# Taking the experts' second bias (b2) out of the expert products and adding it in a phase of its own, in two layers of a four-layer transformer stack on one core

**Profile.** The page is one execution under the profiler, slowest core; times in us unless marked ns, Lnnn a source line. Parts: engine busy times, 40 slices in busy tenths (PEclk is TensorE's granted clock), DMA queues, the critical chain, the costliest instruction groups (busy, mean ns, idle before and its releaser), DMA issues. The chain is left out here.

```text
span 2450.8 us, 34137 instructions
## 1 busy us (share of the span) xinstructions
PE 2078.2 (85%) x13331; PEld 1676.0 (68%) x13331; DVE 1348.9 (55%) x2555; ACT 978.6 (40%) x1938; POOL 253.0 (10%) x207
## 2 busy tenths in 40 slices
PE   6698789999799999999999886489956777885886
PEld 5388678888687888888888776378933554554554
DVE  2589555777576443444443213656546556454885
ACT  2143355555353444444444321035333354554222
POOL 1234200000000000000000002247720000000000
PEclk7699889999899999999999996689977867897989
DMA  2465322233112211111000000354363001000000
GB/s 78 164 191 143 64 69 69 70 103 103 36 35 73 49 35 35 35 52 35 26 9 1 10 4 2 127 173 118 69 141 102 2 19 35 18 18 36 1 9 26
DMA packets 111562, 146.02 MB, mean 60 GB/s; under 512 B 6744, under 2 KB 94727, under 8 KB 111144
## 3 DMA queue, kind: packets, MB, share of 16 engines
q1 hardware_dynamic: 101292, 130.00, 17.6%
q0 software_dynamic: 10112, 13.85, 3.3%
HBM read 121.85 MB, written 21.99 MB: 59 GB/s over the span
## 5 line engine op out<-in xcount | busy, mean ns | idle before, releaser
L1584 DVE TENSOR_TENSOR m_h_lo<-m_hf,m_h_hi 128x512 fp32r<-128x512 f32 x256 | 172.0, 689 | 358.6 <-ACT m_hf L1559 356.9
L1556 ACT ACTIVATE m_h_hi<-m_h_ps,m_bT 128x512 fp32r<-128x512 f32 x256 | 177.0, 691 | 367.3 <-PE m_h_ps L396 347.4
L1559 ACT ACTIVATE m_hf<-m_h_ps,m_bT 128x512 f32<-128x512 f32 x256 | 175.0, 684 | 0.0
L604 POOL DMA_INDIRECT token_sums<-e_y,slot_row x56 | 145.3, 2594 | 167.7 <-DVE e_y L712 155.6
L674 ACT ACTIVATE e_h_hi<-e_h_ps,e_b1T 128x320 fp32r<-128x320 f32 (+1 forms) x128 | 77.9, 609 | 176.3 <-PE e_h_ps L396 171.1
L1296 DVE TENSOR_TENSOR c_h_lo<-c_hf,c_h_hi 128x512 fp32r<-128x512 f32 x120 | 82.2, 687 | 74.2 <-ACT c_hf L1255 73.1
L736 DVE TENSOR_TENSOR e_h_lo<-e_hf,e_h_hi 128x320 fp32r<-128x320 f32 (+1 forms) x128 | 74.1, 588 | 85.6 <-ACT e_hf L677 84.1
L1823 POOL MEMSET n_bias<- 128x256 f32 x1 | 0.3, 312 | 1081.9 <-POOLq L59 1081.9
L1252 ACT ACTIVATE c_h_hi<-c_h_ps,c_b 128x512 fp32r<-128x512 f32 x88 | 61.7, 701 | 109.7 <-PE c_h_ps L396 109.1
L396 PE MATMUL m_y_ps<-m_h_hi,l_w_1hi 128*128 128x512 f32 x256 | 100.3, 392 | 3.4 <-issue 3.4
L396 PE MATMUL m_y_ps<-m_h_hi,l_w_0hi 128*128 128x512 f32 x256 | 99.7, 389 | 1.4 <-ACT m_gT L1570 1.4
(11 more groups left out here) (646 smaller groups left out, 5565.6 us busy)
## 6 DMA issues: line engine op xcount, KB each, us to landing
cT<-in_L_ffn_W_dram SPq DMA_DIRECT2D x30, 1024.0 KB, 5.5
res<-in_L_cond_ew_dram SPq DMA_DIRECT2D x22, 1024.0 KB, 5.5
cT<-in_L_ffn_w_dram SPq DMA_DIRECT2D x16, 1024.0 KB, 6.0
res<-gates_rows SPq DMA_DIRECT2D x8, 1024.0 KB, 15.3
l_mod<-modulation_rows SPq DMA_DIRECT2D x16, 512.0 KB, 6.8
token_rows<-d_tok SPq DMA_DIRECT2D x2, 2112.0 KB, 9.3
token_sums<-res SPq DMA_DIRECT2D x2, 2048.0 KB, 8.3
res<-token_sums SPq DMA_DIRECT2D x8, 512.0 KB, 5.5
```

The costliest lines, as they stand in the source:

```text
L604: pool.indirect_dma_start(out=sums, out_offset=bass.IndirectOffsetOnAxis(ap=st.slot_row[0:r, e, j:j + 1], axis=0), in_=y[0:r, e % 2, j, :] ...
L1556: act.activation(hs[0][:, f, :], h_ps[:, f % HB, :], ACT.Relu, bias=bT[:, at:at + 1])
L1559: act.activation(hf[:, f % HB, :], h_ps[:, f % HB, :], ACT.Relu, bias=bT[:, at:at + 1]).then_inc(act_done, 1)
L1584: dve.tensor_tensor(hs[1][:, f, :], hf[:, f % HB, :], hs[0][:, f, :].bitcast(F32), ALU.subtract).then_inc(h_ready, 1)
```

**Starting point.**

| what | value |
|---|---|
| median of 3 runs | 2453.47 us |
| the profiled execution, its time / its span | 2452.52 / 2450.8 us |
| TensorE, VectorE, ScalarE, GpSimd busy | 85%, 55%, 40%, 10% |
| mean granted clock of TensorE | 0.90 |
| layer 0: dispatch | 81.7 to 108.3 us |
| layer 0: entry of the experts phase to its first expert product | 108.3 to 124.0 us, 15.7 us |
| layer 2: one step of the search loop, with the turns of the residual (1510.58 to 1513.41 us) and without (1538.89 to 1541.72 us) | 2.83 and 2.83 us |
| layer 2: dispatch | 1557.5 to 1584.5 us |
| layer 2: entry of the experts phase to its first expert product | 1584.5 to 1603.2 us, 18.7 us |

**Task.**

```python
# for each expert e and each token t that it has
h[t] = gelu(x[t] @ w1[e] + b1[e])
y[t] += gate[t, e] * (h[t] @ w2[e] + b2[e])
# so that the part of the second bias is, over all experts,
y[t] += sum_e gate[t, e] * b2[e]          # (N, 8) @ (8, D)
```

**Modification.** The products with K of 2, the splitting of b2 and its load leave the experts phase; the first down product into each PSUM bank now starts the accumulation. A new phase `bias2_phase` stands between router and dispatch in both layers: it turns the gates of 16 tiles of 128 tokens, copies them to SBUF, multiplies each tile's 8x128 gates by the 8x256 b2 in float32, and adds the products to `st.res` on VectorE. In layer 2 the turns of the residual move from the search loop into this phase, ahead of each tile's product, and ScalarE copies them to `st.res`. The search loop of TensorE, unrolled before, becomes a loop of the engine.

```diff
...
-def routed_moe_phase(nc, sem, st, tag, rows, sums, slots, W1, b1, W2, b2, func, spares, res_in, later_weights=None):
+def routed_moe_phase(nc, sem, st, tag, rows, sums, slots, W1, b1, W2, func, spares, res_in, later_weights=None):
     names = ("b_in b_turned b_kept w1_hi w2_hi w1_split w2_split x_turned x_hi x_ready up_done act_done h_ready "
-             "y_done scaled b2_in b2_hi b2_lo b2_ready ones_set").split()
+             "y_done scaled").split()
     b_in, b_turned, b_kept, w1_hi, w2_hi, w1_split, w2_split, x_turned, x_hi, x_ready, up_done, act_done, h_ready, \
-        y_done, scaled, b2_in, b2_hi, b2_lo, b2_ready, ones_set = (sem(f"{tag}_{x}") for x in names)
+        y_done, scaled = (sem(f"{tag}_{x}") for x in names)
     w1_in, w2_in = ([sem(f"{tag}_{x}_in{i}") for i in range(2)] for x in ("w1", "w2"))
...
         b1T = sb("b1T", [P, E8 * FC])
-        b2_raw = (y[0:2, :, :, :].rearrange("p a j d -> p (a j d)") if 2 * J == E8 else sb("b2_raw", [2, E8 * D])[:, :])
-        b2_high = w1s[1][0][0:2, :, :].rearrange("p c f -> p (c f)")
-        b2_pair, two_ones = sb("b2_pair", [2, E8 * D], F32R), sb("two_ones", [2, P], F32R)
         w1_raw = [s[:, 0, :].rearrange("p (c f) -> p c f", c=KC) for s in spares]
...
         def _(sp):
-            sp.dma_start(b2_raw, b2.rearrange("e d -> (e d)").partition_broadcast(2)).then_inc(b2_in, 16)
             for e in range(E8):
...
                     pe.wait_ge(scaled, e * J)
-                else:
-                    pe.wait_ge(b2_ready, 1)
-                for j, (_, r) in enumerate(tiles):
-                    pe.matmul(y_ps[0:r, j // 2, j % 2, :], two_ones[:, 0:r], b2_pair[:, e * D:(e + 1) * D],
-                              start=(j % 2 == 0), stop=False, skip_group_check=True)
                 for f in range(FC):
                             last = pe.matmul(y_ps[0:r, j // 2, j % 2, :], hs[h][:, f, a:a + r], w2s[e % 2][w][:, f, :],
-                                             start=False, stop=(f == FC - 1 and i == 2),
+                                             start=(f == 0 and i == 0 and j % 2 == 0), stop=(f == FC - 1 and i == 2),
                                              skip_group_check=True)
...
             pieces = rounding.pieces(dve) if rounding else iter(())
-            dve.tensor_scalar(two_ones[:, :], st.ones[0:2, :], 1.0, None, ALU.mult).then_inc(ones_set, 1)
-            dve.wait_ge(b2_in, 16)
-            dve.tensor_copy(b2_high, b2_raw).then_inc(b2_hi, 1)
-            dve.wait_ge(b2_hi, 1)
-            dve.tensor_tensor(b2_pair[:, :], b2_raw, b2_high.bitcast(F32), ALU.subtract).then_inc(b2_lo, 1)
-            dve.wait_ge(b2_lo, 1)
-            dve.wait_ge(ones_set, 1)
-            dve.tensor_copy(b2_pair[0:1, :], b2_high[0:1, :].bitcast(F32)).then_inc(b2_ready, 1)
             w1_high(0)
...
-def l2_router_phase(nc, sem, st, srcT, accT, W):
+def l2_router_phase(nc, sem, st, srcT, W):
...
         t_ps = mem.enter_context(nc.psum_tensor("r2_t_ps", [P, 512], F32))
-        rows_ps = mem.enter_context(nc.psum_tensor("r2_rows_ps", [P, 3, 2, D], F32))
-        rows_turned, rows_kept = sem("r2_rows_turned"), sem("r2_rows_kept")
         c0, c1, c2, c3 = sem("r2_c0"), sem("r2_c1"), sem("r2_c2"), sem("r2_c3")
...
             pe.wait_ge(c2, 2 * NT)
-            for i in range(STEPS):
+            with pe.Fori(0, STEPS) as i:
                 pe.wait_ge(counted, i + 1)
                           stop=True).then_inc(total_made, 1)
-                if i < NT // 2:
-                    if i >= 3:
-                        pe.wait_ge(rows_kept, i - 2)
-                    for j in range(2):
-                        for c in range(KC):
-                            last = pe.transpose(rows_ps[:, i % 3, j, c * P:(c + 1) * P],
-                                                accT[:, c, (2 * i + j) * P:(2 * i + j + 1) * P], st.ident[:, :])
-                    last.then_inc(rows_turned, 1)
             pe.wait_ge(levelled, 1)
...
             act.activation(by_tile(sc[:, :, :]), r.g[:, :, :], ACT.Copy).then_inc(c3, 1)
-            for i in range(NT // 2):
-                act.wait_ge(rows_turned, i + 1)
-                act.activation(st.res[:, 2 * i:2 * i + 2, :], rows_ps[:, i % 3, :, :], ACT.Copy).then_inc(rows_kept, 1)
-            act.wait_ge(rows_kept, NT // 2)
...
             link(dve.tensor_tensor(st.gates[:, :, :], r.g[:, :, :], by_tile(st.mask[:, :, :]), ALU.mult))
+
+
+def bias2_phase(nc, sem, st, tag, gates, acc, b2s, accT=None):
+
+    in_, turned, kept = sem(tag + "_in"), sem(tag + "_turned"), sem(tag + "_kept")
+    made, moved, added = sem(tag + "_made"), sem(tag + "_moved"), sem(tag + "_added")
+    with nc.sbuf_tensor(tag + "_b2", [E8, D], F32) as b2, \
+            nc.sbuf_tensor(tag + "_gT", [E8, N], F32) as gT, \
+            nc.psum_tensor(tag + "_g_ps", [P, NB, BLK], F32) as g_ps, \
+            nc.psum_tensor(tag + "_y_ps", [P, 4, 2, D], F32) as y_ps, nc.Block() as block:
+
+        @block.sync
+        def _(sp):
+            sp.dma_start(b2[:, :], b2s).then_inc(in_, 16)
+
+        @block.tensor
+        def _(pe):
+            for t in range(NT):
+                pe.transpose(g_ps[0:E8, t // TPB, (t % TPB) * P:(t % TPB + 1) * P], gates[:, t, :],
+                             st.ident[:, :]).then_inc(turned, 1)
+            pe.wait_ge(in_, 16)
+            for t in range(NT):
+                if t >= 4:
+                    pe.wait_ge(added, t - 3)
+                if accT is not None:
+                    for c in range(KC):
+                        pe.transpose(y_ps[:, t % 4, 1, c * P:(c + 1) * P], accT[:, c, t * P:(t + 1) * P], st.ident[:, :])
+                pe.wait_ge(kept, t // TPB + 1)
+                pe.matmul(y_ps[:, t % 4, 0, :], gT[:, t * P:(t + 1) * P], b2[:, :], start=True, stop=True).then_inc(made, 1)
+
+        @block.scalar
+        def _(act):
+            for b in range(NB):
+                act.wait_ge(turned, (b + 1) * TPB)
+                act.activation(gT[:, b * BLK:(b + 1) * BLK], g_ps[0:E8, b, :], ACT.Copy).then_inc(kept, 1)
+            if accT is not None:
+                for t in range(NT):
+                    act.wait_ge(made, t + 1)
+                    act.activation(acc[:, t, :], y_ps[:, t % 4, 1, :], ACT.Copy).then_inc(moved, 1)
+
+        @block.vector
+        def _(dve):
+            for t in range(NT):
+                dve.wait_ge(made, t + 1)
+                if accT is not None:
+                    dve.wait_ge(moved, t + 1)
+                dve.tensor_tensor(acc[:, t, :], y_ps[:, t % 4, 0, :], acc[:, t, :], ALU.add).then_inc(added, 1)
+            dve.wait_ge(added, NT)
...
                         *w("L3_cond_", "w_ada", "b_ada"), ada_rows)
+        bias2_phase(nc, sem, st, "b20", st.gates, st.res, *w("L0_ffn_", "b2"))
         dispatch_phase(nc, sem, st, "d0", st.cT2, rows, sums)
-        routed_moe_phase(nc, sem, st, "e0", rows, sums, CAPACITY, *w("L0_ffn_", "w1", "b1", "w2", "b2"), ACT.Gelu, [st.cT, st.cT2], res_in[0],
+        routed_moe_phase(nc, sem, st, "e0", rows, sums, CAPACITY, *w("L0_ffn_", "w1", "b1", "w2"), ACT.Gelu, [st.cT, st.cT2], res_in[0],
                          [*w("L3_ffn_", "w_gate", "w_up", "w_down"), kept_gu, kept_dn])
...
         l2_cond_phase(nc, sem, st, st.cT, st.cT2, *w("L2_cond_", "Wx", "Wh", "b"))
-        l2_router_phase(nc, sem, st, st.cT2, st.cT, *w("L2_ffn_", "Wr"))
+        l2_router_phase(nc, sem, st, st.cT2, *w("L2_ffn_", "Wr"))
+        bias2_phase(nc, sem, st, "b23", st.gates, st.res, *w("L2_ffn_", "b2"), accT=st.cT)
         dispatch_phase(nc, sem, st, "d2", st.cT2, rows, sums)
-        routed_moe_phase(nc, sem, st, "e3", rows, sums, CHOSEN, *w("L2_ffn_", "W1", "b1", "W2", "b2"), ACT.Gelu, [st.cT, st.cT2], res_in[1])
+        routed_moe_phase(nc, sem, st, "e3", rows, sums, CHOSEN, *w("L2_ffn_", "W1", "b1", "W2"), ACT.Gelu, [st.cT, st.cT2], res_in[1])
         sem.layer_end()
         names = "w_q b_q w_k b_k w_v b_v w_o b_o w_f1 b_f1 w_f2 b_f2".split()
```

**Predicted.** The prediction took the new phases, alone between router and dispatch behind barriers, to add their whole length: +28 us, less 5.3 and 6.5 given back, made +16. It forecast 2470 us, between 2460 and 2484.

**After the run.** The kernel now needs 1.3% more time.

The kernel after takes 2481.4 us (median of 4 runs, 2478.63 to 2486.49) against 2452.99 us before (2452.27 to 2453.83): 28.4 us more. Eleven executions of it are on record in all, from 2478.63 to 2487.5 us with a median of 2485.1, so a median of four is good to some 4 us. The ratio of the times is 1.0128, 95% interval [1.0114, 1.0142], and it agrees with the eleven: by it the kernel is about 31 us slower. The profiled execution took 2481.35 us, its span is 2479.6 us against 2450.8.

What follows compares the result with a forecast made beforehand.

Steps and rivals of the forecast that it cites:

- The direction: Whole kernel: slower, with a chance of 0.92, against 0.05 for the same and 0.03 for faster.
- the frame: New phase between router and dispatch, nothing beside it: all its length added, +28 us, less 5.3 and 6.5 given back.
- The price of the new phases: Between router and dispatch: about 12 us in layer 0 and 16 in layer 2, +28 us.
- The forecast of +16: Whole kernel: 28 us added by the phases, less 5.3 and 6.5 us given back.
- the phases at full clock, 12 and 16 us: New phases of layers 0 and 2: full clock expected once the transposes are through, sixteen products taking 7 us.
- the low clock throughout: New phases, slow side: products at the low clock throughout would add 14 us more.
- The search loop gives nothing back: Layer 2 search loop: its step is 2.83 us with the transposes and without, so removing them gains nothing.
- The products with a K of 2: Experts phases: their removal gives 3.8 us in layer 2 and perhaps half of 2.9 in layer 0.
- The gathers come sooner without the splitting of b2: Head of the experts phases: gathered rows expected 4 us sooner in layer 2 and 2.5 in layer 0.
- All that was given back together: Experts phases of both layers: 5.3 us from the products with K of 2 and 6.5 from earlier gathered rows.

**Why the prediction was too low.**

The prediction gave 2470 us in a range of 2460 to 2484, that is 1.0067 times the kernel before; measured were 2481.4 us in the median of four executions, 2485.1 in that of all eleven, and a ratio of 1.0128 [1.0114, 1.0142]. The direction was right, and so was the frame, a stage whose whole length is added against a smaller sum that comes back. The price of the new phases was sized 20.6 us too low. Two things hid a part of it: the experts gave back 4.6 us more than predicted (16.4 against 11.8), and 3.4 us went in stretches that the change doesn't touch. The forecast of +16 and these three make the 28.8 us between the two traces; that 2481.4 lies inside the range at all is owed to the last two, and not to the price of the phases.

**The main cause of the slowdown.** The bias phase is a stage of its own between two barriers, with nothing beside it. It adds 15.4 us in layer 0 and 33.2 in layer 2, 48.6 us in all, and only about 16 us come back in the experts phases. Of those 48.6 us, 28 are the serial stages themselves and about 21 come from TensorE's products having a K of 8. With the same products padded with zeros to a K of 128, and nothing else changed but the two memsets that this needs, the phases took 11.6 and 16.4 us, and the kernel took 2460.3 us, 1.0026 [1.0014, 1.0037] times the kernel before.

**The step that failed: the phases at full clock, 12 and 16 us.** The prediction took sixteen products at 0.44 us each, with the full clock there once the gate transposes were through, and it took a tile's transposes and product to follow each other without a gap. Both were wrong for a K of 8.
- The clock. In layer 0 the granted clock rose to 0.94 after the gate transposes and then fell to 0.50, 1.2 GHz, while only products with a K of 8 ran; each took 0.85 us, where at full clock it takes 0.43. In layer 2 it was 0.50 throughout. With the transposes of the residual moved back into the search loop, sixteen such products ran back to back, TensorE busy for all of 14.00 us, and the clock was still 0.50. With K of 128 it was 1.00. The Trainium skill, "TensorE: Matmul & The Clock Gate", Part 1, describes the low state as the one of an idle engine and the high one as that of a busy engine; this trace doesn't bear that out for a K of 8, since there the engine was never idle and the clock was low.
- The pauses, a term that the prediction didn't have. In layer 2 TensorE changed between transposes with a K of 128 and a product with a K of 8 twice a tile, and stood 0.2 us ahead of the product and 0.3 us behind it, 8 us over sixteen tiles. Taking two tiles at a time halved the changes, and at the same low clock a pair took 3.04 us in place of 3.54. With K of 128 for both there were no pauses. The Trainium skill, "TensorEngine Tiling (Array Packing)", section Key Properties, says: "Changing tiling mode (not just tile) drains the TensorE". The 0.2 and 0.3 us measured at each change would agree with it if a change of K from 128 to 8 is one of that kind, which no run here shows.

With the two put right the sum comes out: 16 products at 0.85 us, 32 transposes at 0.21 and 32 pauses at 0.25 make 28.3 us, and the gate transposes, the last tile's copy and add and the barrier add 5. That is the 33.2 us of layer 2. The prediction had named the low clock throughout as the danger on the slow side, at 14 us for the products, and ended its range there; with the transposes and the pauses it was 21.

**The search loop gives nothing back: right.** From its first step's product to the gates it took 46.4 us before and 46.5 after. The transposes had been free there and cost 15 us behind the barrier: the layer 2 phase fell from 33.2 to 18.6 us when they were put back in the loop.

**The products with a K of 2: right on the path, too small.** The prediction had 3.8 us for layer 2 and 1.5 for layer 0, from the columns alone; 5.9 and 3.7 came back. A group of four cost 0.84 us in the one expert that was read, and not 0.48. The likely reason is that these too stand between products with a K of 128: in the kernel with two tiles taken at a time, a pair of products with a K of 8 at the full clock also took 0.2 us more than its passes need. No run tested it for a K of 2. Eight experts at 0.84 us would make 6.7 us for layer 2, and with b2 left out altogether its experts took 6.5 us less than before (200.0 against 206.5). In layer 0 the stretch is less steady: with b2 left out it took 166.5 us at a mean granted clock of 0.95, against 167.8 before (0.96) and 164.1 after (0.98). So part of the 3.7 us is the clock's, and how much is the products' stays open.

**The gathers come sooner without the splitting of b2: right.** Predicted were 2.5 and 4 us, measured 2.8 and 4.0. With the splitting alone put back into the kernel after, a gather's issue took 3.67 us again, and the first product came 3.1 us later in both layers; in layer 2 the last 0.9 us of the 4.0 are not accounted for. The Trainium skill, "SBUF — State Buffer", section "Who interferes with whom", has it that a GpSimd instruction waits in full while VectorE, in its faster mode of two ports, holds the pair that both share. The issue that ended 0.1 us behind VectorE's copy agrees, though no run shows the mode that VectorE was in.

**All that was given back together: about right.** The prediction had 11.8 us. The two traces have 16.4, and a kernel that leaves b2 out took 15.4 us less than the kernel before. The 4.6 us by which this was too small hid part of the 21 us by which the phases were.

What stays open: three stretches without any changed instruction differ from trace to trace by 2 to 8 us: the gates of layer 0 come at 77.6 to 80.5 us, the experts of layer 0 take 164.0 to 166.5 us in the kernels without the products with K of 2, and layer 3 takes 618 to 626. With the turns put back, and with b2 left out, the granted clock over part of the last two was lower than in the kernel after. The three kernels that keep TensorE's unrolled search loop (before, b2 left out, turns put back) have the three longest times in both, 166.4 us and more and 621 us and more, and the four in which it is a loop of the engine have 164.1 us and less and 619 us and less. That is one trace each, and no run changed the loop alone, so a share of the loop's form in this is neither shown nor ruled out. For this reason too the turns put back saved 8 to 12 us of time, where the phase itself shrank by 14.6.

**What to carry to other kernels.**

Work that is folded into a busy stage, or that runs in the gaps of another engine's chain, has a price there of its own: look at what is free (transposes in a search loop whose step was 2.83 us with them and without) before it is moved behind a barrier, where each microsecond counts in full. Before a product with a small K is priced by its columns at full clock, look for one like it in the trace, and for the granted clock while nothing but such products run; padding K with zeros cost two memsets beside the gate transposes here and gave back 21 us. Price a change of K between neighbouring products as well, about 0.2 to 0.3 us each time.

**What the runs showed of the hardware that was not expected.**

- Back-to-back products with a K of 8 left the granted clock at 0.50 with TensorE busy for 14.00 of 14.00 us, and let it fall from 0.94 in layer 0. The same products with a K of 128 were granted 1.00.
- A change from K of 128 to K of 8 cost 0.2 us and the change back 0.3 at the low clock, and about 0.2 each at the full clock. Neither the weight loads nor the products ran ahead over it.
- A GpSimd gather whose issue takes 0.95 us by itself took 3.67 us beside VectorE's splitting of b2 and the copy of w1 that follows, and ended 0.1 us behind that copy.
